# A fused attention and mixture-of-experts kernel: five and three list scatters instead of four and four, and three shared loads sent between the weight loads

### Which function is being tuned?

```python
x = x + xattn(layernorm(x), ctx, ctx)          # softmax(q k^T) v, Wo, residual, second layernorm
xf = layernorm(x)                              # T = 4096 tokens
scores = softmax(xf @ Wg)
weights, indices = top_k(scores, 4)
for e in range(32):
    tok = tokens that chose e                  # a list for each expert
    y = y.at[tok].add(swiglu(xf[tok], W1[e], W2[e], W3[e]) * w[:, None])
z = swiglu(xf, Ws1, Ws2, Ws3)                  # the shared layer
out = x + y + z
```

### Which lines change?

Of the scatters in the second and third tile of a group, the second tile now sends five and the third three (before, four and four). The three loads of 512 KB that SyncE sent before the last group's weight loads now follow one each behind the steps of that group's first three tiles.

```diff
@@ SyncE
             for p in range(2):
                 sp.wait_ge(x2_stored[p], 16 * MID // 2)
-            load_xg(0)
-            load_xg(1)
-            load_x2g(2)
             sp.wait_ge(s["scores_psum"], (NT - 2 * TG) * SB)
             sp.wait_ge(s["out_psum"], NT - 2 * TG)
             for t in range(TG):
                 load_experts(EARLY + (MIDDLE - EARLY) * t // TG, EARLY + (MIDDLE - EARLY) * (t + 1) // TG, "weights")
                 step(NG // 2 - 1, 1, t)
+                if t < 2:
+                    load_xg(t)
+                elif t == 2:
+                    load_x2g(2)
@@ GpSimd, step(j, p, t)
                 if t < 3 and live(jh, ph):
-                    scatter_rows(jh, ph, *((7 if live(j, p) else 5, 8), (8, 12), (12, 16))[t])
+                    scatter_rows(jh, ph, *((7 if live(j, p) else 5, 8), (8, 13), (13, 16))[t])
```

### What did one profiled run look like?

One profiled execution on the slowest core, in us unless ns is written; L12 is line 12 of the kernel. 1 busy time (PEld: TensorE's weight loads), 2 busy tenths in 40 slices (PEclk: granted clock), 3 DMA queues, 4 the chain that ended last, 5 costly groups with the idle time before them and its releaser, 6 DMA issues.

```text
span 762.9 us, 18754 instructions
## 1 busy us (share of the span) xinstructions
PE 731.3 (96%) x4227; PEld 580.6 (76%) x4228; DVE 513.1 (67%) x1681; ACT 463.7 (61%) x1820; POOL 375.8 (49%) x373
## 2 busy tenths in 40 slices
PE   6988999999999999998989987999999999999997
PEld 4765777777777777775776676889999999999666
DVE  3854547385977868593869654656666666666798
ACT  2666677778786868766761414667666666666300
POOL 1001152324666666666467745766666666666300
PEclk9999999999999999999999999999999999999999
DMA  8821254323445454569937948987777777766998
GB/s 307 256 67 29 70 164 168 125 98 119 160 150 176 157 177 145 187 207 364 328 127 270 379 154 294 298 265 222 236 228 231 234 225 233 229 198 191 405 416 331
DMA packets 110064, 164.46 MB, mean 216 GB/s; under 512 B 11494, under 2 KB 94516, under 8 KB 108468
## 3 DMA queue, kind: packets, MB, share of 16 engines
q1 hardware_dynamic: 96127, 121.81, 49.1%
q0 software_dynamic: 13824, 41.96, 15.1%
q10 hardware_dynamic: 52, 0.01, 0.0%
HBM read 90.01 MB, written 78.97 MB: 221 GB/s over the span
## 4 chain that ended last, share of the span: by engine, by line
PE 71%; DVE 6%; issue 6%; DMA 5%; ACT 4%; SPq 4%; POOL 3%; DVEq 0%; ACTq 0%; POOLq 0%
PE psum L1866 15%; PE psum L1650 14%; PE psum L1749 14%; PE psum L1586 9%; PE psum L1873 7%; PE psum L1779 4%; DVE big L1547 3%; ACT sm L960 3%; DMA big<-y_d 3%; PE psum L1609 2%; POOL expert_lists L795 2%; PE psum L1794 2%; SPq L466 1%; PE psum L1624 1%; SPq L636 1%
## 5 line engine op out<-in xcount | busy, mean ns | idle before, releaser
L838 POOL DMA_INDIRECT y_d<-sm,yrow x160 | 153.6, 960 | 97.6 <-DVE yrow L1519 73.0
L1866 PE MATMUL psum<-xbT,w_now 128*128 128x128 f32 x1280 | 171.3, 277 | 1.0 <-issue 0.5
L809 POOL TENSOR_TENSOR sm<-sm,sinv 128x1232 f32<-128x1232 f32 x32 | 71.8, 2245 | 183.5 <-DVE sinv L1177 183.4
L960 ACT ACTIVATE sm<-psum,nmax 128x77 f32<-128x77 f32 x512 | 158.1, 371 | 4.4 <-DVE nmax L1170 4.3
L1866 PEld LDWEIGHTS psum<-xbT,w_now 128*128 128x128 f32 x1280 | 156.5, 193 | 3.6 <-issue 2.4
L795 POOL DMA_INDIRECT expert_lists<-rows,slot x128 | 125.3, 979 | 58.4 <-issue 35.9
L1749 PE MATMUL psum<-big,pT 128*128 (+1 forms) x640 | 144.9, 382 | 0.0
L1650 PE MATMUL psum<-big,xnT 128*128 (+2 forms) x384 | 139.7, 514 | 0.0
L1749 PEld LDWEIGHTS psum<-big,pT 128*128 128x128 f32 x640 | 120.3, 192 | 15.2
L960 ACT ACTIVATION_READ_ACCUMULATOR sm<-psum,nmax 128x1 f32 x512 | 129.9, 254 | 0.0
L1650 PEld LDWEIGHTS psum<-big,xnT 128*128 128x128 f32 x384 | 70.8, 191 | 57.9 <-issue 52.4
(11 more groups left out here) (211 smaller groups left out, 955.5 us busy)
## 6 DMA issues: line engine op xcount, KB each, us to landing
xblk<-expert_lists SPq DMA_DIRECT2D x160, 160.0 KB
y_d<-zero SPq DMA_DIRECT2D x32, 512.0 KB
big<-y_d SPq DMA_DIRECT2D x8, 2048.0 KB, 17.6
big<-in_L_ffn_W SPq DMA_DIRECT2D x16, 320.0 KB
expert_lists<-expert_lists SPq DMA_DIRECT2D x32, 160.0 KB
xin<-in_x SPq DMA_DIRECT2D x36, 128.0 KB, 2.4
xres<-in_x SPq DMA_DIRECT2D x8, 512.0 KB, 5.4
x_d<-x SPq DMA_DIRECT2D x8, 512.0 KB, 3.1
```

What stands on the lines that cost most here:

```text
L809: pool.tensor_tensor(e3, e3, sinv[:, t % 2, :].unsqueeze(2).to_broadcast([P, NH, SK]), ALU.mult).then_inc(s["probs_ready"], 1)
L838: pool.indirect_dma_start(out=y_d, out_offset=bass.IndirectOffsetOnAxis(ap=yrow[:, q:q + 1], axis=0), in_=eo[:, q, :], in_offset=None).the ...
L960: last = nc.scalar.activation(sm[:, t % 2, h * SK:(h + 1) * SK], head_scores(h, h + 1), ACT.Exp, bias=nmax[:, t % 2, h:h + 1], accum_out=s ...
L1866: last = mm(bank(2 + q % 2)[:, i * P:(i + 1) * P], w_now[:, q % 2, i, k, :], xbT[:, q % 2, k, :], start=k == 0, stop=k == KC - 1)
```

### How fast was the old version?

| what | value |
| --- | --- |
| time, median of 3 runs | 765.89 us (763.4 to 766.87) |
| time of the profiled execution | 764.71 us |
| its span | 762.9 us |
| TensorE (PE) busy | 731.3 us, 96% of the span |
| VectorE (DVE) busy | 513.1 us, 67% |
| ScalarE (ACT) busy | 463.7 us, 61% |
| GpSimd (POOL) busy | 375.8 us, 49% |
| DMA, mean over the span | 216 GB/s |

### What happened to the run time?

Run time stayed within half a per cent, down by 0.31%.

The changed kernel takes 760.97 us (median of 13 runs, 759.57 to 764.17). The kernel before, run beside it, takes 763.68 us (13 runs, 762.22 to 766.87); of the three runs of the first table two are the slowest of these thirteen. The ratio is 0.9969, with a 95% interval of 0.9955 to 0.9984: 1.2 to 3.4 us less. In a second series the changed kernel took 760.93 us against 762.96 us, 0.9977 (0.9961 to 0.9992).

A forecast was written before the change was run, and what follows sets the result against it. The prediction took TensorE to bound the stretch from 330 to 450 us. It summed 1.3 us from the seventh group, 0.4 from the last and 0.3 from emptier queues to 2.0: 765.9 - 2.0 = 763.9 us, range 761.7 to 766.4.

The forecast's parts named there:

- The start of the sum: The whole kernel's time before the change, 765.9 us, from which the forecast took 2.0 us.
- What bounds the stretch: From 330 to 450 us TensorE bounds; at the seventh group's rows it loses 3.0 us behind ScalarE's wait for a scatter.
- The earlier send: A group's last scatter leaves about 1.26 us earlier, giving 1.3 us at the seventh group and 0.4 at the last.
- the load part takes nothing away: Before the last group, moving three loads costs nothing: SyncE hardly waits, weights start some 2 us sooner, loads precede their use.
- emptier queues: A term of the sum for the DMA queues: some 0.3 us gained.
- the way to slower: Zero store and moved load ahead of the seventh group's last scatter hold it 2.7 us longer: 767.3 us.
- All carried to the end: After the groups, all 2.0 us of gain reach the kernel's end, since TensorE's work releases what follows.
- a quick landing: Were the scatter's landing as quick as the median, all 3.0 and 0.4 us would come back: 762.5 us.

### Why the prediction came out as it did

The forecast was 763.9 us (761.7 to 766.4), 2.0 us less than before. Measured were 760.97 us, outside the range, and a gain of 1.2 to 3.4 us, which holds the 2.0. The size of the net gain was near; the level was off, and two terms inside the sum were wrong and offset each other, so that the net gain came out near was luck.

**The start of the sum.** It was 765.9 us, the median of three runs from 763.4 to 766.87. Thirteen runs gave 763.68. That step, "765.9 - 2.0", put the forecast 2.2 us too high, and the range of 2.2 us downwards left no room for it; from 763.68 the same sum gives 761.7 us.

**What bounds the stretch: right.** ScalarE writes rows (those of the sixth group, in the seventh group's last tile; the prediction called them the seventh's) only when a list scatter has landed, and TensorE stalls behind that: 1.92 and 1.07 us before, 0.70 and 1.07 us after.

**The earlier send: right in kind, too small.** It was sized at one scatter's pitch, 1.3 us, and 0.4 at the end of the last group. The fifth scatter fits as forecast (the multiply's wait falls from 1.72 to 0.20 us), and the end of the last group gains 1.60 - 1.09 = 0.51 us. But with five and three scatters alone the kernel takes 758.98 us against 763.56, 4.4 us less by the ratio of 0.9942 (2.9 to 6.0). In its trace the stall loses 1.92 us instead of 1.3, since the scatter lands in 5.79 us rather than 6.51, and the 20 output matmuls behind the stall take 4.48 us instead of 5.85. The second term, 1.37 us, was not in the sum. It stood in the trace of before: the same 20 matmuls took 5.85 us behind the stall and 4.48 us a tile later, and the granted clock between 350 and 354 us was 0.57 to 0.58.

**The loads: "the load part takes nothing away" was wrong; beside the earlier send they cost.** The forecast had them give 0.3 us by emptier queues, and named as the way to slower that the zero store and the first moved load hold up the last scatter, at 2.7 us. The landing is held up, at somewhat over a quarter of that: it takes 0.78 us longer than with the scatters alone (and with four and four scatters 0.65 us longer with the loads moved than without). Store and load are indeed sent at 339.50 and 340.09 us, just ahead of the last scatter at 340.15. But the weights come sooner too. The forecast had them start some 2 us sooner; that holds for those of the last group's first tile, while the second tile's start 0.6 us behind that scatter (340.78 us), where before it was 3.4 us (344.53 and 341.08): about 4 us sooner, counted from a common mark in the two traces. Whether the store, the load or these weights hold the scatter up was not tried, only that moving the loads does it. TensorE then idles 1.77 us instead of 1.07, its clock falls, and the 20 matmuls take 6.17 us instead of 4.48: 0.70 + 1.69 = 2.4 us by the traces, 2.0 us by the medians (760.97 against 758.98). With the loads alone moved and the scatters left at four and four, the kernel takes 764.46 us, 1.0000 of before (0.9985 to 1.0015): there the longer landing stands in the trace, but a cost in time is not shown. The Trainium skill, "DMA: Bandwidth & Descriptors", section "SWDGE vs HWDGE vs iDMA", says that transfers issued by GpSimd and by SyncE run on the same 16 DMA engines and that an engine takes turns between the queues of the two. The trace agrees in that the scatter is slowed and not shut out: 2.62 us to the rows in a run whose weight loads were held until it had landed, 5.79 to 7.16 us where they were not.

**"All carried to the end": not shown in general.** The forecast carried every gain to the end, as what follows is released by TensorE's work. With five and three scatters alone the lead at the end of the last group, 4.08 us, is about what the time gains. But with TensorE's stall filled by 16 thrown-away transposes in the kernel before, the trace is 1.53 us ahead there and the time 0.9994 of before, and with the loads alone moved 1.87 us behind and 1.0000. And TensorE itself waits behind the shared layer, 4.34 us before and 2.12 us after, for a load of the experts' rows.

**The main cause of the measured outcome.** The last list scatter leaves about 1.27 us earlier. With nothing else changed that brings 4.4 us (758.98 us), of which the moved loads keep 2.0 from the kernel. In the trace of the changed kernel TensorE's stall is 1.77 us instead of 2.99 and that of the end of the last group 0.51 us shorter, 1.7 us together; the clock drop behind the stall stays (6.17 us for the 20 matmuls, before 5.85). So by the trace 1.4 us are gained, and the rows at the end of the last group come 1.61 us earlier, counted from a common mark at 312 us. That the rest of the span, 449.93 against 451.37 us, is also 1.4 us shorter is no second proof: behind those rows the changed kernel's trace loses 1.52 us to a slower clock in the shared layer (16 matmuls in 5.60 us, before 4.08), is then 0.22 us behind, and comes ahead again only by a shorter first wait for the experts' rows (2.12 us, before 4.34). The rest of the measured 2.4 us lies inside its interval.

**The clock.** That the idle time brings it down behind this stall is shown by a run of the kernel before with 16 thrown-away transposes in the gap: in its profile the rows came as late and the DMA moved as much, the clock stayed at 1.00, and the 20 matmuls took 4.48 us. The Trainium skill, "TensorE: Matmul & The Clock Gate", section "What's actually happening", describes a gate with two rates, 1.2 and 2.4 GHz, set by how busy the array has lately been; the granted 0.50 (with the loads alone moved, 352 to 354 us) and 1.00 are these two levels, and the clock that holds when the gap is filled agrees. What is not shown is that the kernel with the filled gap is faster as a whole: 0.9994 (0.9978 to 1.0011).

**A part that stayed open.** Could the slow landing be avoided? Holding the weights until the scatter had landed removed the stall in the seventh group, but the weights then lay over the last group's last scatter, where TensorE idled 3.88 us, and the kernel took 761.86 us (0.9988 of before), so that the 3.4 us less which the forecast gave to a quick landing did not come. Another order of the loads that spares both was not tried.

### What carries over to other kernels?

Price a stall of TensorE by its idle time and by the matmuls behind it: compare them with the same work a tile later, since a slower group there belongs to the stall. Of a change in two parts, time each part: here one brought 4.4 us and the other took 2 back, which the sum hid. Read two traces part by part from a common mark, since equal totals can hide differences that offset each other. And take the starting level from more than three runs when the forecast gain is smaller than their spread.

### What did the runs show of the hardware?

TensorE's clock fell behind two gaps of 0.70 and 1.07 us with 0.66 us of transposes between them, and behind longer ones: the 20 matmuls that take 4.48 us took 6.17 us behind 1.77 us of idle, 5.85 behind 2.99 and 7.07 behind 3.63. Behind a single gap of 1.07 or 1.16 us it did not fall, nor behind one of 1.60 us at the end of the last group (4.55 us); behind one of 1.92 us ahead of the shared layer's last 16 matmuls it fell in six of the eight profiles (5.50 to 5.60 us; in the changed kernel 5.60) and not in two (4.08 us; the kernel before is one). So the length of one gap alone does not tell. An indirect scatter of 128 rows, of which the quickest landed in 2.5 us, needed 5.8 to 7.2 us to the rows that wait for it while SyncE's traffic kept the DMA at about 350 GB/s (352 from 340 to 350 us in the kernel before), and 2.62 us with that traffic held back. Of this, 0.65 to 0.78 us came with moving the loads, by which a store and a load of 512 KB each went out ahead of it and more weights around it.
